# Last expert's down products in plain fp32 by token tile, and two adds of the weighted sum on GpSimd

**Profile.** One profiled execution on the slowest core, in us unless ns is written; L12 is line 12 of the kernel. 1 busy time (PEld: TensorE's weight loads), 2 busy tenths in 40 slices (PEclk: granted clock), 3 DMA queues, 4 the chain that ended last, 5 costly groups with the idle time before them and its releaser, 6 DMA issues.

```text
span 76.1 us, 1586 instructions; the slowest of 8 cores (75.5 to 76.1 us)
## 1 busy us (share of the span) xinstructions
PE 71.5 (94%) x531; PEld 66.0 (87%) x531; DVE 53.4 (70%) x144; ACT 53.1 (70%) x139; POOL 27.0 (36%) x39
## 2 busy tenths in 40 slices
PE   5999988999999999998999999899999999999960
PEld 2398977979999999996888997799999999999950
DVE  1444488491099598999777657877757689999950
ACT  0742653999999999999244637249999999994000
POOL 6220003299999998299254560000000000000000
DMA  0959999997069509930000000000004940000002
GB/s 1 177 142 226 278 325 306 334 357 286 13 172 306 177 4 241 243 75 0 0 0 0 0 0 0 0 0 0 9 4 129 254 168 9 0 0 4 0 0 69
DMA packets 3207, 8.20 MB, mean 108 GB/s; under 512 B 496, under 2 KB 1408, under 8 KB 3200
## 3 DMA queue, kind: packets, MB, share of 16 engines
q1 hardware_dynamic: 2480, 6.90, 31.1%
q0 software_dynamic: 288, 1.05, 6.0%
q10 hardware_dynamic: 432, 0.16, 0.8%
HBM read 7.96 MB, written 0.15 MB: 107 GB/s over the span
## 4 chain that ended last, share of the span: by engine, by line
PE 81%; DVE 10%; issue 5%; ACT 1%; DVEq 0%
PE up_ps L415 8%; PE up_ps L416 7%; PE up_ps L421 7%; PE down_ps L469 7%; PE up_ps L402 7%; PE down_ps L466 6%; PE down_ps L465 6%; PE down_ps L453 6%; PE up_ps L531 4%; PE up_ps L309 3%; PE down_ps L339 3%; DVE down_ps L838 2%; DVE hlo L808 2%; PE down_ps L359 2%; PE up_ps L525 1%
## 5 line engine op out<-in xcount | busy, mean ns | idle before, releaser
L984 POOL TENSOR_TENSOR wlo<-wraw,whi 128x512 fp32r<-128x512 f32 (+1 forms) x16 | 19.6, 1252 | 4.4 <-ACT whi L569 3.0
L630 ACT ACTIVATE hF<-up_ps,pcol 128x256 f32<-128x256 f32 x42 | 17.2, 473 | 3.1 <-PE up_ps L402 2.6
L415 PE MATMUL up_ps<-zhi,wlo 128*128 128x256 f32 x54 | 15.9, 294 | 0.0
L416 PE MATMUL up_ps<-zhi,whi 128*128 128x256 f32 x54 | 15.0, 278 | 0.0
L421 PE MATMUL up_ps<-zlo,whi 128*128 128x256 f32 x54 | 14.9, 277 | 0.0
L469 PE MATMUL down_ps<-hlo,whi 128*128 128x256 f32 x50 | 14.4, 288 | 0.3 <-DVE hlo L808 0.2
L465 PE MATMUL down_ps<-hhi,wlo 128*128 128x256 f32 x50 | 14.0, 281 | 0.0
L466 PE MATMUL down_ps<-hhi,whi 128*128 128x256 f32 x50 | 14.0, 280 | 0.0
L808 DVE TENSOR_TENSOR hlo<-hF,hhi 128x512 fp32r<-128x512 f32 x14 | 9.6, 689 | 2.9 <-ACT hhi L637 1.6
L415 PEld LDWEIGHTS up_ps<-zhi,wlo 128*128 128x128 f32 x54 | 10.2, 188 | 0.2
L416 PEld LDWEIGHTS up_ps<-zhi,whi 128*128 128x128 f32 x54 | 10.1, 188 | 0.1
(11 more groups left out here) (166 smaller groups left out, 128.3 us busy)
## 6 DMA issues: line engine op xcount, KB each, us to landing
wraw<-experts SPq DMA_DIRECT2D x8, 512.0 KB, 10.4
gbc<-gate_rows SPq DMA_DIRECT2D x4, 512.0 KB, 5.2
whi<-experts POOLq DMA_DIRECT2D x2, 512.0 KB, 5.8
shp<-decay_shapes SPq DMA_DIRECT2D x1, 192.0 KB, 5.3
wattn<-attn_weights SPq DMA_DIRECT2D x1, 132.0 KB, 4.1
wattn<-attn_weights SPq DMA_DIRECT2D x1, 128.0 KB, 2.4
xs<-x_rows SPq DMA_DIRECT2D x1, 64.0 KB, 2.0
xs<-x_rows ACTq DMA_DIRECT2D x1, 64.0 KB, 2.2
```

The lines of the kernel that those rows point to most:

```text
L415: pe.matmul(dst, w1lo[:, e, tile(d)], zhi[:, :], start=True, stop=False)
L416: pe.matmul(dst, w1hi[:, e, tile(d)], zhi[:, :], start=False, stop=False)
L630: act.activation(h, up, ACT.Relu, bias=pcol[:, COL_B1 + n:COL_B1 + n + 1]).then_inc(relu_done, 1)
L984: pool.tensor_tensor(wlo[:, e, n, cols], wraw[:, e, n, cols], whi[:, e, n, cols].bitcast(F32), ALU.subtract).then_inc((w1lo_done, w2lo_don ...
```

**Starting point.**

| what | value |
|---|---|
| median of 3 runs | 77.91 us |
| the profiled execution, its time | 77.88 us |
| its span (slowest core; all cores 75.5 to 76.1) | 76.1 us |
| granted TensorE clock, every core | 1.0 |
| TensorE busy | 71.5 us (94%) |
| VectorE busy | 53.4 us (70%) |
| ScalarE busy | 53.1 us (70%) |
| GpSimd busy | 27.0 us (36%) |
| chain that ended last | PE 81%, DVE 10%, issue 5%, ACT 1% |

**Reference program.**

```python
def ffn(x):                       # attention, then 8 experts, all of them used
    a = softmax((x @ Wq + bq) @ (x @ Wk + bk).T * H**-0.5) @ (x @ Wv + bv) @ Wo + bo
    x = x + a
    gates = softmax(x @ Wg + bg)                        # [256, 8]
    hmid = relu(einsum('sh,ehd->sed', x, W1) + b1)      # d = 512 for each of 8 experts
    eout = einsum('sed,edh->seh', hmid, W2) + b2
    return x + einsum('se,seh->sh', gates, eout)

x = x + 0.5 * ffn(layernorm(x))                         # stage one
x = x + decayed_causal_retrieval(layernorm(x))
x = x + 0.5 * ffn(layernorm(x))                         # stage two
```

**Modification.** In stage one the last expert's first pair (14) also becomes WHOLE, so it is no longer split, and neither is that expert's W2. The last expert's down products are now done by token tile, tile 1 first, each tile into a PSUM bank of its own, and the weighting of each tile waits for that tile alone. The weighted values of experts 4 and 5 are written to SBUF and added to the sum by GpSimd, behind its weight splits; VectorE's add for expert 6 follows theirs. One PSUM tile of the later fold changes its bank.

```diff
-MODE = ((WHOLE,) * WHOLE_UP + (IN_BANK,) * (NPAIR - 1 - WHOLE_UP) + (WHOLE,),
+MODE = ((WHOLE,) * WHOLE_UP + (IN_BANK,) * (NPAIR - PPE - WHOLE_UP) + (WHOLE,) * PPE,
...
-W_HALF = PAIR * P
+ON_POOL = (4, 5)
...
-            5: ((6, 0),), 6: ((6, 1),), 9: ((7, 0),), 10: ((7, 1),)}
+            5: ((6, 0),), 6: ((6, 1),), 9: ((7, 0),)}
...
+        end_down_ps = (up_ps[0][:, 0:P], down_ps[3][:, 0:P])
...
-        center_ps = (up_ps[0][:, 0:P], up_ps[1][:, 0:P])
+        center_ps = (up_ps[2][:, 0:P], up_ps[1][:, 0:P])
...
+            def end_downs():
+
+                e = NE - 1
+                pe.wait_ge(sum_done, e - 3)
+                for t in (1, 0):
+                    for d in range(DQ):
+                        p = NPAIR - PPE + d // PAIR
+                        if t == 1 and d % PAIR == 0:
+                            pe.wait_ge(relu_done, PAIR * (p + 1))
+                        cols = slice((d % PAIR) * SEQ + t * P, (d % PAIR) * SEQ + (t + 1) * P)
+                        last = pe.matmul(end_down_ps[t], wraw[:, e, 1, tile(d)], kept(0, p)[:, cols], start=(d == 0), stop=(d == DQ - 1))
+                    last.then_inc(down_ready, 1)
...
-                for p in range(1, NPAIR + LAG):
+                for p in range(1, NPAIR + LAG - PPE):
...
-                    if LAG <= p < LAG + NPAIR - k * PPE:
+                    if LAG <= p < LAG + NPAIR - PPE:
                         down(k, p - LAG)
                 if k == 0:
+                    end_downs()
                     fold()
...
-                dve.scalar_tensor_tensor(out=gated[e % 4], in0=down_ps[e % 4][:, 0:SEQ],
+                dst = late_gated[:, ON_POOL.index(e), :] if k == 0 and e in ON_POOL else gated[e % 4]
+                dve.scalar_tensor_tensor(out=dst, in0=down_ps[e % 4][:, 0:SEQ],
...
             def finish():
                 e = NE - 1
-
-                dve.wait_ge(down_ready, NPAIR)
-                for t in (1, 0):
-                    dve.scalar_tensor_tensor(out=end_gated[:, tile(t)], in0=down_ps[e % 4][:, tile(t)],
+                for n, t in enumerate(ORDER):
+                    dve.wait_ge(down_ready, NPAIR - TL + n + 1)
+                    dve.scalar_tensor_tensor(out=end_gated[:, tile(t)], in0=end_down_ps[t],
...
-                            if e < NE - 3:
+                            if e < NE - 3 and not (k == 0 and e in ON_POOL):
                                 add(k, e)
...
-                add(k, NE - 3)
+                if k:
+                    add(k, NE - 3)
                 gate(k, NE - 2)
                 add(k, NE - 2)
...
-            for e in range(CASTS_AHEAD_OF, NE):
-                split_w_lo(e)
+            split_w_lo_part(NE - 1, 0)
             split_w_lo(0)
             split_w_lo_part(1, 0)
+            for i, e in enumerate(ON_POOL):
+                pool.wait_ge(sum_done, e)
+                pool.wait_ge(gate_done, e + 1)
+                pool.tensor_tensor(facc[:, :], late_gated[:, i, :], facc[:, :], ALU.add).then_inc(sum_done, 1)
```

More of the change, by code:

```diff
@@ L151, in macaron @@
         end_gated = sb("end_gated", [P, SEQ])
+        late_gated = sb("late_gated", [P, len(ON_POOL), SEQ])
         half_gate = sb("half_gate", [P, TL])
@@ L258, in down_of @@
         def down_of(k, p):
+            if k == 0 and p >= NPAIR - PPE:
+                return down_ready, NPAIR
             return down_ready, NPAIR * k + p + 1
@@ L567, in cast_w_hi @@
                 act.wait_ge(w_in[e], 16)
-                cols = slice(0, W_HALF if (e, n) == (NE - 1, 1) else HID)
-                act.copy(whi[:, e, n, cols], wraw[:, e, n, cols]).then_inc((w1hi_done, w2hi_done)[n][e], 1)
+                act.copy(whi[:, e, n, :], wraw[:, e, n, :]).then_inc((w1hi_done, w2hi_done)[n][e], 1)
             def inverse_std(n, i, t):
@@ L983, in split_w_lo_part @@
                     pool.wait_ge((w1hi_done, w2hi_done)[n][e], 1)
-                pool.tensor_tensor(wlo[:, e, n, cols], wraw[:, e, n, cols], whi[:, e, n, cols].bitcast(F32), ALU.subtract
+                pool.tensor_tensor(wlo[:, e, n, :], wraw[:, e, n, :], whi[:, e, n, :].bitcast(F32), ALU.subtract
                                    ).then_inc((w1lo_done, w2lo_done)[n][e], 1)
```

**Effect.** The edit cost 1.8% of the run time.

| | before | changed |
|---|---|---|
| median | 77.94 us | 79.19 us (79.04 to 79.32, 4 runs) |
| ratio | | 1.0176, 95% interval 1.0153 to 1.0199 |
| profiled execution: time, slowest span | 77.88, 76.1 us | 79.32, 77.0 us |
| time less slowest span, profiled execution | 1.78 us | 2.32 us |
| fastest and slowest core | 75.5, 76.1 us | 75.0, 77.0 us |

The kernel is 1.8% slower by the ratio, and its medians are 1.25 us apart, four times the 0.3 us that were forecast. Two things strike at once. The cores drifted apart, and the time outside the span grew as well: in the four runs it was 2.32, 2.28, 2.24 and 2.29 us, while the slowest spans were 76.8 to 77.0. So of about 1.3 us, 0.8 lie in the span and 0.5 outside it.

The account below looks back on a forecast made before the run. TensorE and VectorE were taken as full at the end of stage one, with the sum then held by GpSimd's adds behind its splits; the fold moves by 0.3 us: 77.9 + 0.3 = 78.2 us, 77.6 to 78.6 eight times in ten.

Parts of the forecast that it names:

- TensorE's products of the last expert end about 0.65 us earlier: End of stage one: with a split and two adds off VectorE and plain fp32 products, TensorE gains about 0.65 us.
- the gain is lost because GpSimd adds only behind its splits: GpSimd, end of stage one: adds stand behind splits busy until 36.14 and end near 36.95 and 37.7 us.
- the fold's weighted product moves by 0.3 us, from 38.37 to 38.65: Fold after stage one: its product that started at 38.37 starts near 38.65, after the last expert's weighting.
- "nothing of the change moves" the start of the splits: GpSimd's last three weight splits start when the cast weights land at 32.34 us, unmoved by the change.
- the time moves as the chain in the span does: Behind the fold: normalisation, retrieval and stage two move by the same 0.3 us, 77.9 + 0.3 = 78.2.
- GpSimd's adds take the 0.45 us of VectorE's: Rival at GpSimd's sum: second add ends near 37.1, fold begins 0.3 us early, for 77.6; no separate chance given.
- TensorE falls to its lower clock level: Rival behind the fold: after about 1 us idle, about 2 us of products double, 80.2; slower by over 2%: 0.04.

**Why the prediction was wrong.**

The forecast was 78.2 us and the kernel took 79.19, 1.25 us more than the 77.94 before. The main cause, 0.8 of the 1.25 us: the sum of stage one was handed to GpSimd behind three weight splits (3.8 us) that can't begin before a transfer lands, and so the sum, the fold and all of stage two wait for that transfer on each core. With only the two adds moved to GpSimd the kernel took 78.98 us against 77.90, ratio 1.0133; with the adds back on VectorE and the rest of the change kept it took 77.84, ratio 0.9987; with the adds on GpSimd but one of the three splits behind them it took 77.99 against 77.80, ratio 1.0029; there the fold followed the start of the splits by 4.58 us, where it was 5.82. These three and the traces show the cause of the part in the span. The rest, 0.5 us outside the span, is measured but not explained. What the adds would gain ahead of all three splits was not measured at full clock.

- **That TensorE's products of the last expert end about 0.65 us earlier, near 37.2, since VectorE loses a split and an add ahead of them and they become plain fp32.** Right as to the end, 37.16 instead of 37.86, and partly by luck. VectorE's last split began at 33.84 and not at 34.1. The plain products took 1.95 us (35.21 to 37.16) and not 1.72: by token tile, one tile's block started 0.89 us before the next and the last ran for 1.06. And from its own terms, 35.3 and 1.72, the forecast should have had 37.0. With the adds back on VectorE part of the gain stayed: the slowest spans were 75.6 to 76.0 instead of 76.1 to 76.5.
- **That the gain is lost because GpSimd adds only behind its splits.** Right in the mechanism. The two adds were forecast to end at 37.7 and ended at 37.88; together they took 1.53 us.
- **That the fold's weighted product moves by 0.3 us, from 38.37 to 38.65.** This is the first term that was mis-sized: it moved by 0.80, to 39.17. Of the missing 0.5 us, 0.13 came with the operand, ready at 38.73 instead of the forecast 38.6: the splits began at 32.61 instead of the 32.34 of the one core that was read, and steps behind them that were shorter than forecast gave half of this back. The other 0.4 is TensorE's own queue, a term that the forecast left out. TensorE did the fold's products of the sum and the centring product in its order from 38.43 on, so the weighted product started at 39.17, 0.44 us after its operand, where 0.05 had been allowed. In the kernel before, those products ran while VectorE weighted the last expert, and cost next to nothing.
- **That "nothing of the change moves" the start of the splits.** Nearly true of its mean over the cores (31.9 us before, 31.6 with the change) and of no use for the time. The forecast used one core's 32.34 us. Over the cores of one execution the splits began at 30.59 to 32.61 in the changed kernel and at 30.18 to 33.19 where only the adds were moved. Each core's fold followed 5.8 us behind wherever the transfer set the pace, and the time is the slowest core's. Before, a late transfer was harmless: the core with 32.97 had its fold at 37.70 like its neighbour with 32.34. The changed kernel's cores thus spread over 75.0 to 77.0 us, against 75.5 to 76.1.
- **That the time moves as the chain in the span does.** This term was missing. The time less the slowest span went from 1.7 or 1.8 us to 2.24 to 2.32, some 0.5 of the 1.25 us. It was 1.72 to 1.79 with the two adds alone moved, 2.02 to 2.08 with the last expert's first pair alone made plain fp32, 1.97 to 2.11 with its products by token tile as well, and 2.24 to 2.34 with all of the change, in whatever order GpSimd worked and at either clock.
- **The two rivals.** That GpSimd's adds take the 0.45 us of VectorE's did not come: they took about 0.77 each. That TensorE falls to its lower clock level in its idle time ahead of the fold did not come either: it idled 1.27 us and its granted clock stayed at 1.00 in that run.

With the terms as measured the sum closes: 0.8 us in the span (77.0 or 76.9 against 76.1) and 0.5 outside it, against 1.25 of the medians.

**What to carry to other kernels.**

When work goes to an engine that looks idle (GpSimd was busy 36% of the span), ask what stands ahead of it in that engine's queue at that moment, and what that waits for; here VectorE waited 2.1 us for 1.5 us of work. The Trainium skill's page "Perfetto Trace Analysis", section "Optimizing Scalar/DVE Operations", says that with a saturated VectorE, offloading some work to ScalarE or even GpSimd may make sense, and warns that between VectorE and GpSimd it might not help, because the two share an SBUF read port. Here it did not help either, 78.98 us against 77.90 with the adds alone moved, but the traces show another reason: what stood ahead in GpSimd's queue. VectorE's splits took 0.69 us each before and after. A wait for a transfer should be read on every core and not on one, since a chain that hangs on it ends with the latest of them. And an engine that runs ahead only because it has to wait anyway loses that lead when its first operand comes late: count its queued work into the new chain.

**What the runs showed of the hardware.**

- The same transfer of cast weights, issued by GpSimd at about 27 us, let the splits begin anywhere from 30.2 to 33.2 us over the cores and kernels traced. The order of the cores changed from one execution to the next: core 3 was last in the kernel before (32.97), core 4 in the changed one (32.61).
- The time outside the slowest span depends on the program: 1.74 us before and 2.29 with the change, within 0.06 of that in each run. Plain fp32 for one pair brought 0.3, GpSimd's adds brought 0.27 more on top of it and nothing without it. It does not follow the number of instructions in the profile: 1586 before and with the adds alone moved (1.74 and 1.75 us outside the span), 1576 with plain fp32 alone (2.03), 1592 with the products by token tile as well (2.03) and with all of the change (2.29). Why is open; nothing in the trace lies there.
- On one chip TensorE's granted clock averaged 0.81 of full from 22 to 30 us, between its levels of 1.2 and 2.4 GHz, and the kernel before took 80.66 to 81.01 us. There TensorE hid the wait for GpSimd: with the adds alone moved the kernel took 80.85 against 80.66, where at full clock it was 78.98 against 77.90.
- A VectorE add of a per-partition scalar to 128x256 fp32 values in SBUF took 1.07 us when it started during a GpSimd tensor-tensor instruction, 0.34 alone, and ended 0.15 us after the GpSimd instruction. The Trainium skill's page "SBUF — State Buffer", section "Who interferes with whom", says that the two share a port pair, that between GpSimd and a VectorE instruction in a 2-port mode the one which issues first holds it for its whole instruction, and that tensor_scalar is among the VectorE operations that can enter such a mode; the trace agrees.
